# Adding the residual input on VectorE instead of through TensorE and ScalarE

**Profile.** One profiled execution on the slowest core, in us unless ns is written; L12 is line 12 of the kernel. 1 busy time (PEld: TensorE's weight loads), 2 busy tenths in 40 slices (PEclk: granted clock), 3 DMA queues, 4 the chain that ended last, 5 costly groups with the idle time before them and its releaser, 6 DMA issues.

```text
span 495.9 us, 6531 instructions
## 1 busy us (share of the span) xinstructions
PE 436.7 (88%) x1682; PEld 246.8 (50%) x1682; DVE 426.5 (86%) x821; ACT 384.2 (77%) x647; POOL 369.1 (74%) x419
## 2 busy tenths in 40 slices
PE   3708676779999999999999999999999899998996
PEld 2306563455445644565445654654465446544552
DVE  2379999999999999999999999998999999664453
ACT  4397787689978997899879987899799966366532
POOL 3636989996999789987999699969997999511000
PEclk9957988899999999999999999999999999999999
DMA  6184578665444645475446535554555542000000
GB/s 193 48 305 130 208 234 304 218 200 181 163 134 164 204 153 168 153 226 177 144 154 198 190 129 184 199 164 159 159 167 166 184 151 93 22 1 0 22 0 21
DMA packets 32328, 75.24 MB, mean 152 GB/s; under 512 B 3268, under 2 KB 15508, under 8 KB 32292
## 3 DMA queue, kind: packets, MB, share of 16 engines
q1 hardware_dynamic: 31916, 74.81, 46.1%
q10 hardware_dynamic: 376, 0.03, 0.1%
HBM read 72.16 MB, written 2.62 MB: 151 GB/s over the span
## 4 chain that ended last, share of the span: by engine, by line
PE 50%; ACT 17%; issue 13%; DVE 11%; POOL 7%; DMA 1%; ACTq 0%; DVEq 0%; POOLq 0%
PE y_bank L968 13%; ACT decay L697 5%; PE misc L895 5%; DVE h_s L1185 4%; PE r_bank L956 4%; PE p_bank L936 3%; DVE in_bank L1174 3%; PE x_bank L882 3%; PE p_bank L944 3%; PE p_bank L940 3%; PE p_bank L937 3%; PE p_bank L946 3%; PE p_bank L945 3%; ACT L639 2%; POOL acc L558 2%
## 5 line engine op out<-in xcount | busy, mean ns | idle before, releaser
L968 PE MATMUL y_bank<-work,w_sb 128*128 128x512 f32 (+1 forms) x208 | 113.1, 633 | 1.9 <-ACT v L776 1.9
L571 POOL TENSOR_TENSOR acc<-acc,hc 128x512 f32<-128x512 f32 x77 | 98.6, 1281 | 6.0
L567 POOL TENSOR_TENSOR hc<-h_s,c_all 128x512 f32<-128x512 f32 x77 | 98.6, 1281 | 4.9 <-DVE h_s L1185 4.9
L705 ACT ACTIVATE work<-p_bank,vec 128x512 f32<-128x512 f32 (+1 forms) x104 | 70.6, 679 | 32.2 <-PE p_bank L940 32.2
L1174 DVE TENSOR_TENSOR in_bank<-u_bank,b_all 128x512 f32<-128x512 f32 x128 | 88.5, 691 | 1.8
L1194 DVE SCALAR_TENSOR_TENSOR work<-p_bank,vec,work 128x512 f32<-128x512 f32 (+1 forms) x104 | 76.6, 737 | 12.6 <-ACT work L705 12.2
L1185 DVE TENSOR_TENSOR_SCAN h_s<-decay,carry,in_bank 128x512 f32<-128x512 f32 x64 | 81.7, 1277 | 1.2
L697 ACT ACTIVATE decay<-dt_sb,a_neg 128x512 f32<-128x512 f32 x128 | 82.1, 713 | 0.3
L1185 DVE TENSOR_TENSOR_SCAN h_s<-decay,in_bank 128x512 f32<-128x512 f32 x64 | 77.9, 1217 | 1.2
L721 ACT ACTIVATE work<-work 128x512 f32<-128x512 f32 (+1 forms) x104 | 62.2, 626 | 15.9 <-DVE work L1194 6.3
L558 POOL TENSOR_TENSOR acc<-h_s,c_all 128x512 f32<-128x512 f32 x51 | 65.4, 1283 | 6.7 <-DVE h_s L1185 6.7
(11 more groups left out here) (160 smaller groups left out, 672.9 us busy)
## 6 DMA issues: line engine op xcount, KB each, us to landing
b_all<-bc_scratch SPq DMA_DIRECT2D x64, 512.0 KB, 4.8
c_all<-bc_scratch SPq DMA_DIRECT2D x64, 512.0 KB, 4.0
x_sb<-in_L_attn_x_dram SPq DMA_DIRECT2D x8, 256.0 KB, 3.1
out_dram<-v SPq DMA_DIRECT2D x8, 256.0 KB, 2.4
work<-in_L_ffn_w_dram SPq DMA_DIRECT2D x2, 704.0 KB, 5.2
w_sb<-in_L_ffn_w_dram SPq DMA_DIRECT2D x1, 704.0 KB, 8.9
bc_scratch<-bc_rows SPq DMA_DIRECT2D x8, 64.0 KB, 2.8
decay<-in_L_wmod_dram SPq DMA_DIRECT2D x1, 384.0 KB, 4.2
```

The lines of the kernel that those rows point to most:

```text
L567: pool.tensor_tensor(hc[:, t % 2, :], h, c_all[:, slot(k, n), :], ALU.mult).then_inc(cmul, 1)
L571: pool.tensor_tensor(a, a, hc[:, t % 2, :], ALU.add).then_inc(acc_step, 1)
L705: act.activation(u3[0:m, g % 2, :], p3_bank[0:m, :], ACT.Identity, bias=vec[0:m, B3 + j:B3 + j + 1])\
L968: pe.matmul(y_bank[:, :], w2_sb[0:m, j, :], hg[0:m, slot_of(k, q), :], start=first, stop=last)\
```

**Starting point.**

- time, median of 3 runs: 500.57 us (498.69 to 501.19)
- the profiled execution: its time: 497.7 us
- the profiled execution: span: 495.9 us
- TensorE matmuls busy: 436.7 us, 88%
- VectorE busy: 426.5 us, 86%
- ScalarE busy: 384.2 us, 77%
- GpSimd busy: 369.1 us, 74%
- chain of waits, by engine: TensorE 50%, ScalarE 17%, issue 13%, VectorE 11%, GpSimd 7%

**Reference program.**

```python
h = _layernorm(x) * (1 + ca) + sa
xc = silu(causal_conv(h))                     # 4 taps, one per feature
y = scan(xc, dt, A, B, C) + D_param * xc      # 16 states per feature
x = x + ga * y                                # "x2" below
h = _layernorm(x) * (1 + cb) + sb
x = x + gb * (moe_top2_of_8(h) + shared_expert(h))
```

**Change tried.** VectorE reads the bank and x, and writes x2 = bank + x to SBUF, at half-step 3 of the step after; the moments are then taken from x2 in SBUF. The identity product on TensorE and the copy on ScalarE are gone, and the first of the small products now starts the accumulation in the bank. x is now needed until x2 is written, so its ring has four places instead of three, while a load is issued at the same point as before. In the prologue on TensorE, six identity products that nothing reads (`warm(6)`) come first; the second batch of modulation products moves ahead of the transposition of chunk 0, with two more such products behind it; and the product for the step sizes comes ahead of the one for B and C.

```diff
-XRING = 3
+XRING = 4
...
-SCAN = dict(decay_end=7, skip=13, gates=13, x2_start=23)
+SCAN = dict(decay_end=7, skip=13, gates=13)
...
-HEAD = dict(x2_stats=3, x2_out=5, xn2=7, ...
+HEAD = dict(x2_stats=3, x2_out=3, xn2=7, ...
...
# ScalarE
-                if (k := due("x2_out", t)) is not None:
-                    act.wait_ge(x2_ready, k + 1)
-                    act.wait_ge(st2_done, k + 1)
-                    if k >= 2:
-                        act.wait_ge(out_ready, k - 1)
-                    act.activation(x2[:, k % 2, :], x2_bank[:, :], ACT.Copy).then_inc(x2_done, 1)
...
# TensorE, prologue
+            def warm(times):
+                for _ in range(times):
+                    pe.matmul(r_bank[:, 0:P], ident[:, :], ident[:, :], start=True, stop=True)
             pe.wait_ge(id_set, 1)
+            warm(6)
             pe.wait_ge(cond_ready, 1)
...
             pe.transpose(p3_bank[0:R, 0:P], dt_rows[:, :], ident[:, :]).then_inc(dtT, 1)
+            pe.wait_ge(mods_ready, 1)
+            for j in range(2, 6):
+                mm = pe.matmul(p1_bank[:, NB * j:NB * j + NB], wmod_sb[:, j * P:(j + 1) * P], cond_t[:, :],
+                               start=True, stop=True)
+            mm.then_inc(mod_ps, 1)
+            warm(2)
...
-            for j in range(2, 6):
-                mm = pe.matmul(p1_bank[:, NB * j:NB * j + NB], wmod_sb[:, j * P:(j + 1) * P], cond_t[:, :],
-                               start=True, stop=True)
-            mm.then_inc(mod_ps, 1)
             convolve(0, 0, TAPS)
-            bc_proj(0)
             pe.wait_ge(stepw_ready, 1)
             step_sizes(0)
+            bc_proj(0)
...
# TensorE, loop
-                pe.matmul(x2_bank[:, :], ident[:, :], x_sb[:, k % XRING, :, :].rearrange("p s d -> p (s d)"),
-                          start=True, stop=False).then_inc(x_used, 1)
...
# VectorE, loop
+                if (k := due("x2_out", t)) is not None:
+                    dve.wait_ge(x2_ready, k + 1)
+                    if k >= 2:
+                        dve.wait_ge(out_ready, k - 1)
+                        dve.wait_ge(xn2, k - 1)
+                    dve.tensor_tensor(x2[:, k % 2, :], x2_bank[:, :],
+                                      x_sb[:, k % XRING, :, :].rearrange("p s d -> p (s d)"), ALU.add)\
+                       .then_inc(x2_done, 1)
                 if (k := due("x2_stats", t)) is not None:
-                    dve.wait_ge(x2_ready, k + 1)
-                    moments_start(1, x2_tok).then_inc(st2_done, 1)
+                    dve.wait_ge(x2_done, k + 1)
+                    moments_start(1, x2[:, k % 2, :].rearrange("p (s d) -> p s d", s=SUB)).then_inc(st2_done, 1)
```

More of the change, by code:

```diff
@@ L83 @@
 FIRST_SUMS = tuple(2 * n + 3 for n in range(NS))
-HEAD = dict(x2_stats=3, x2_out=5, xn2=7, xn2_t=10, h2=10, mask=11, low=9, high=12, logits=12, n_max=12, route_exp=25,
+HEAD = dict(x2_stats=3, x2_out=3, xn2=7, xn2_t=10, h2=10, mask=11, low=9, high=12, logits=12, n_max=12, route_exp=25,
             route_1=24, route_2=25, route_3=30, route_5=31, route_t=31, route_out=32, weight=34, bias=32, out_1=57,
@@ L103 @@
                 _h = (LATE if _k == FAST else LAST_HEAD).get(_name, HEAD[_name])
-            elif _name == "x2_start":
-                _h = SCAN[_name] if _k else FIRST_START
             TIMES[_name][HALF * (_k + _off) + _h] = _k
@@ L354, in adaln_kernel @@
         logits = x2_bank[:, 0:SUB * E].rearrange("p (s e) -> p s e", s=SUB)
-        x2_tok = x2_bank[:, :].rearrange("p (s d) -> p s d", s=SUB)
         names = """vz unit_set halo_set half_set ones_set id_set idb_set selp sel_in pad_set
@@ L365, in adaln_kernel @@
         dt_ready u_ready skip_ready dt_saved decay_ready ub_done scan_done carry_done cmul acc_step acc_used
-        x_used x2_ready x2_done h2_ready hh_ready hi_ready lo_ready lg_ready nmax_ready ls_ready
+        x2_ready x2_done h2_ready hh_ready hi_ready lo_ready lg_ready nmax_ready ls_ready
         ge_ready gsum_ready grec_ready score_ready biased_ready top_ready cut_ready rep_ready rw_ready
@@ L379, in adaln_kernel @@
          dt_ready, u_ready, skip_ready, dt_saved, decay_ready, ub_done, scan_done, carry_done, cmul, acc_step, acc_used,
-         x_used, x2_ready, x2_done, h2_ready, hh_ready, hi_ready, lo_ready, lg_ready, nmax_ready, ls_ready,
+         x2_ready, x2_done, h2_ready, hh_ready, hi_ready, lo_ready, lg_ready, nmax_ready, ls_ready,
          ge_ready, gsum_ready, grec_ready, score_ready, biased_ready, top_ready, cut_ready, rep_ready, rw_ready,
@@ L410, in load_x @@
                 if k >= XRING:
-                    sp.wait_ge(x_used, k - XRING + 1)
+                    sp.wait_ge(x2_done, k - XRING + 1)
                     alone(sp)
@@ L474, in _ @@
                         spread(c, i)
-                if c + XRING < NCH:
-                    load_x(c + XRING)
+                if c + 3 < NCH:
+                    load_x(c + 3)
                 if prep:
@@ L878, in tok_to_feat, with add_transposed @@
                 return mm
-            def add_transposed(to, src, diag, last):
+            def add_transposed(to, src, diag, first, last):
                 for s in range(SUB):
                     mm = pe.matmul(to[:, s * P:(s + 1) * P], src[:, s * P:(s + 1) * P], diag,
-                                   start=False, stop=last and s == SUB - 1)
+                                   start=first and s == 0, stop=last and s == SUB - 1)
                 return mm
@@ L969, in experts_out, with skip_product @@
                   .then_inc(w2_done, 1)
[L971 to L977, removed]
-                pe.matmul(x2_bank[:, :], ident[:, :], x_sb[:, k % XRING, :, :].rearrange("p s d -> p (s d)"),
-                          start=True, stop=False).then_inc(x_used, 1)
-                if k == 0:
-                    pe.wait_ge(xc_ready, 1)
-                    add_transposed(x2_bank, xc[:, 0, :], gate_diag[:, 1, :], False)
+            def skip_product():
+                pe.wait_ge(vec_ready, 1)
+                pe.wait_ge(diag_set, 1)
+                pe.wait_ge(xc_ready, 1)
+                add_transposed(x2_bank, xc[:, 0, :], gate_diag[:, 1, :], True, False)
             def residual_add(k, i):
@@ L989, in residual_add @@
                     pe.wait_ge(cmul, NS * k + group[0] + 1)
+                if k and i == 0:
+                    pe.wait_ge(ls_ready, k)
+                    pe.wait_ge(diag_set, k // PER + 1)
                 last = i == len(groups(k)) - 1
-                add_transposed(x2_bank, acc[:, sums_before(k, i) % ARING, :], gate_diag[:, 0, :], last)\
+                add_transposed(x2_bank, acc[:, sums_before(k, i) % ARING, :], gate_diag[:, 0, :], k > 0 and i == 0, last)\
                     .then_inc(x2_ready if last else acc_used, 1)
@@ L1038, in _ @@
                     experts_out(*tile_of)
-                if (k := due("x2_start", t)) is not None:
-                    residual_start(k)
+                if t == FIRST_START:
+                    skip_product()
                 for k, i in SUM_TIME.get(t, ()):
```

**After the run.** New time over old: 1.0079, so slower.

The change makes the kernel slower: 502.56 us (500.53 to 504.98, 20 runs) against 498.35 us (496.44 to 501.19, 20 runs) before. The ratio is 1.0079, with a 95% interval of 1.0061 to 1.0097, which is 3.9 us more (3.0 to 4.8).

The account below looks back on a forecast made before the run. It took VectorE to bound the first chunks, both engines to be full in the steady part and TensorE to bound the last chunk. 2.2 + 0.9, about 3 us off 500.57 us, gave 497.3 us, range 491.5 to 502.

Parts of the forecast that it names:

- The strongest way to the other side: All chunks: VectorE bounds each, 5.5 us more against 3 us saved, about 503 us; slower by over 0.5% given 0.13.
- neither to show whole: Steady chunks: identity product's removal and new addition each partly hidden, -0.3 to +0.3 us a chunk, zero over seven.
- both engines full: Steady part: TensorE busy 48.96 us and VectorE 48.80 us in 50.
- 0.86 us off the end in the last chunk: Last chunk: TensorE alone bounds, so the 0.86 us it gets back comes off the end.
- the scans are over, TensorE alone bounds: Last chunk: premise that no scans remain and only TensorE limits, for a gain of 0.86 us.
- The prologue: Before chunk 0: new order gains 1.8 - 0.5 - 0.6 us, plus 1.5 us from a faster convolution, about 2.2 us.
- the modulation products: Prologue, TensorE: second batch moves into a stretch of waiting for normalised x, taking 1.8 us off the chain.
- the convolution: Prologue, chunk 0: TensorE kept busy ahead of it, estimated to gain 1.5 us of the 2.5 us difference.
- the transposition: Prologue, chunk 0: two idle products may delay it by about 0.5 us.
- the copy of the rows: Prologue, ScalarE: B and C product ends a product later, delaying this copy and what follows by about 0.6 us.
- reach the end whole: Behind the prologue VectorE runs almost without a gap, so the prologue's about 2.2 us should arrive whole at the end.
- ScalarE's copy was not on the chain: Steady chunks: the copy was not on the chain of waits; no size of its own given.

**Why the prediction was wrong.**

The forecast was 497.3 us, about 3 us faster than the 500.57 us known at that time; measured was 502.56 us, 3.9 us slower than the 498.35 us that the kernel before took over twenty runs. (The terms of the forecast, 2.2 and 0.86 us, add up to 497.5 us.) The strongest way to the other side that was named has VectorE bound every chunk: 8 x 0.69 = 5.5 us more, less the 3 us saved, which ends at about 503 us. Its mechanism is what happened. Its number came so close by luck: the time it started from was 2.2 us too high, and most of the 3 us that it took off did not reach the end.

**Main cause.** The added operation lengthens VectorE's program, and VectorE has next to no slack in the chunks with expert work: it was busy for 51.67 of 52.90 us in chunk 3. The addition of x takes 0.67 us, and in the changed kernel the scan behind it starts 0.70 to 0.86 us later in every one of seven chunks, 5.11 us in sum. With one operation of this length put at the same place into the kernel before, and all the rest left, the kernel became 6.8 us slower (5.8 to 7.7); the loop's part of the change alone cost 5.8 us (4.7 to 6.8). Seven operations of this length, one in each chunk with experts but far from the addition's place, cost 2.6 us (1.6 to 3.5). A part of the difference between the 6.8 and the 2.6 us goes with TensorE's granted clock, which was lower in the executions with the operation at the addition's place (means of 0.954 to 0.964 against 0.963 to 0.966), and the rest is open.

**The step that failed: "neither to show whole", zero in sum for seven chunks.** The forecast called both engines full, and yet counted on the addition being hidden for the most part and on the product's removal paying for the rest, because the chain of waits went through TensorE for the stretch where the addition was to stand (217 to 245 us in chunk 4). In place of zero the seven steps came to 5.11 us, and nothing was paid back. VectorE had no slack there: before the change VectorE's operations followed each other in that stretch with pauses of at most 0.2 us. The chain names one engine where two are full in step. TensorE's next expert product waits for an expert tile that VectorE weighs right behind the addition, so a delay of VectorE moved TensorE's chain along with it.

**The step that failed with it: 0.86 us off the end in the last chunk.** The identity product stands on the chain of waits there, at 415.31 us, and still no gain of it was seen. Without any of the eight identity products, and with x left out, the kernel took 498.00 us against 497.52 us, ratio 1.0000 (0.9976 to 1.0024), though TensorE had 6.6 us less work. At 415 us the scans are not over, the last one starts at 425.76 us, and from 400 to 426 us VectorE is busy for 25.28 of 26.00 us beside TensorE's 25.98. So the premise "the scans are over, TensorE alone bounds" was false for this product. In the trace without it TensorE ran ahead by the 0.86 us, from 0.21 us late to 0.64 us early, and lost the lead 9 us on, at 424.80 us, where it stood idle for 0.61 us until VectorE had made the routing weights. The Trainium skill, Perfetto Trace Analysis, Optimization Strategies, has it that where the matmul engine waits for others, the engines that block it are what to optimise. These runs agree as far as they go: less work on TensorE brought nothing, and more on VectorE cost 2.6 to 6.8 us; none of them takes work off VectorE.

**The prologue: right in size at its own end by luck, wrong in what reaches the end of the kernel.** Forecast were 2.2 us, and VectorE took up chunk 0 2.24 us earlier. Two terms were off against each other: the modulation products took 1.80 us off as forecast; the convolution gained 0.8 us and not 1.5; the transposition was not delayed by the two idle products, for which 0.5 us had been set, as it started at 10.02 us instead of 10.17; and the copy of the rows, now behind the product of B and C, cost about 0.6 us as forecast. The convolution gained less because the idle products did not keep the clock up: in the trace of the changed kernel the granted clock was at its upper level (2.4 GHz) from 4.8 to 8.2 us and at its lower one (1.2 GHz) from 8.2 to 15.0 us, and the convolution ran from 12.06 to 17.21 us. With the prologue's part alone the last scan still came 1.67 us earlier, but the timed runs gave a ratio of 0.9991 (0.9977 to 1.0004), 0.45 us, at most 1.15. So "reach the end whole" failed. In its profiled execution 1.4 us went in the tail, where TensorE's granted clock was lower for a while; whether that holds on average is not shown, so why the gain doesn't reach the end stays open.

**ScalarE's copy was not on the chain: as forecast.** In the trace of the kernel before nothing waited for any of the eight copies. The operation put at the addition's place, with the copy left on ScalarE and the product on TensorE, cost 6.8 us (5.8 to 7.7), and the loop of the change, which has neither, 5.8 us (4.7 to 6.8), the same within the intervals.

**What to carry to other kernels.**

Where two engines were each busy for 97% of a stage, the chain of waits named one of them, and that did not mean that the other had slack. Before moving work between them, look at the receiving engine's own timeline at the place where the work will stand, and at what waits for its next result. Here eight operations of 0.67 us, 5.4 us in all, cost 6.8 us on the engine at 98%, and seven at another place 2.6 us, while 6.6 us of work taken off the engine at 97% brought nothing. To learn what each is worth, take it away on one side and add an empty operation of its length on the other.

**What the runs showed of the hardware.**

**One mask operation of VectorE took 0.42 to 1.56 us, by what GpSimd had under way.** It reads and writes 128x512 words in SBUF. The timelines of the kernel before, VectorE and GpSimd, in chunk 4:

```profile
240.09 1.56 DVE L1286 TENSOR_SCALAR z_pos<-h_t 128x512 uint32<-128x512 uint32 x1 [0.18 <-ACT h_t L814]
...
240.09 1.27 POOL L587 TENSOR_TENSOR work<-r_sb,work 128x512 f32<-128x512 f32 x1
```

The same pair in the changed kernel:

```profile
241.29 0.43 DVE L1289 TENSOR_SCALAR z_pos<-h_t 128x512 uint32<-128x512 uint32 x1
...
241.37 1.48 POOL L584 TENSOR_TENSOR work<-r_sb,work 128x512 f32<-128x512 f32 x1
```

Where both began at 240.09 us, VectorE's mask took 1.56 us and ended 0.29 us behind GpSimd's. Where the mask began 0.08 us ahead, it took 0.43 us, and GpSimd's operation took 1.48 us instead of 1.27. Laid beside before, the scans of the changed kernel are 1.27 us late ahead of this place and 0.23 us late behind it. So in this pair a tenth of a microsecond in the start went with 1.1 us of the mask operation, of which 1.04 us reached the scans. The other mask operations of the kernel before follow the same pattern: where an operation of GpSimd had 0.54 to 1.28 us left when the mask began, the mask ended 0.28 or 0.29 us behind it; in the other two chunks with experts, and in the tail, where GpSimd had nothing under way, it took 0.42 or 0.43 us. The Trainium skill, SBUF — State Buffer, Summary: rules for kernel authors, says that when VectorE is in its 2-port mode, or has two SBUF inputs while GpSimd reads SBUF, the second of the two to issue "fully blocks" until the first is done. The durations agree with that, but for one that recorded starts are too coarse to tell: at 395.98 us in the kernel before the mask is recorded 0.02 us behind GpSimd's operation, and took 0.42 us, while GpSimd's took 1.56 us. In which mode VectorE runs this operation no trace here shows.

**The lower clock in the tail was there in half of the profiled executions.** After the last scans TensorE waits about 1.85 us for ScalarE. In the profiled executions of four of the eight kernels (the change, its prologue alone, its loop alone, the operation at the addition's place) the granted clock then fell to its lower level (1.2 instead of 2.4 GHz) for a while; in the other four it didn't. From the first product after the wait to the final addition the first four took 37.2 to 37.4 us, and the others 35.7 to 35.8 us. TensorE's timeline of the changed kernel there, first at the full clock and then at half of it:

```profile
461.80 0.40 PE L936 MATMUL p_bank<-h_hi,w_lo 128*128 128x512 f32 x1
...
462.91 0.63 PE L944 MATMUL p_bank<-h_hi,w_lo 128*128 128x512 f32 x1
463.34 0.63 PE L945 MATMUL p_bank<-h_lo,w_hi 128*128 128x512 f32 x1
463.77 1.91 PE L967 MATMUL y_bank<-work,w_sb 128*128 128x512 f32 x2
```

Passes start 0.23 us apart at the full clock and 0.43 us apart at the lower one. This is 1.5 us in a span, as much as a part of the change is worth. There is one profiled execution of each kernel, so whether the kernel or chance decides is not shown. But times of one and the same kernel spread with the clock too: of seventeen executions of the kernel before in one series, two had a mean granted clock of 0.953 and took 501.34 and 501.56 us, and the fifteen with 0.961 to 0.969 took 496.78 to 498.65 us. Single executions of this kernel can't be compared closer than that.
